# A fused attention and mixing block: another order of eight steps on TensorE, fewer waits, and the front's normalisation on ScalarE

**Profile.** One profiled execution on the slowest core, in us unless ns is written; L12 is line 12 of the kernel. 1 busy time (PEld: TensorE's weight loads), 2 busy tenths in 40 slices (PEclk: granted clock), 3 DMA queues, 4 the chain that ended last, 5 costly groups with the idle time before them and its releaser, 6 DMA issues.

```text
span 2948.6 us, 62085 instructions
## 1 busy us (share of the span) xinstructions
PE 2739.2 (93%) x22740; PEld 941.1 (32%) x22740; DVE 2573.0 (87%) x4830; ACT 2503.7 (85%) x2830; POOL 376.6 (13%) x754
## 2 busy tenths in 40 slices
PE   8898999999999999999999999999999999997998
PEld 5452222222222222222222222222222222224776
DVE  6777999999999999999999999999999999953773
ACT  5557999999999999999999999999999999994554
POOL 6661000000000000000000000000000000003551
PEclk9999999999999999999999999999999999998999
DMA  5542000000000000000000101010101010014431
GB/s 176 177 157 65 17 20 19 20 21 21 21 21 21 21 21 21 21 21 21 15 27 10 30 8 31 11 31 11 31 11 31 11 31 11 8 51 129 154 118 43
DMA packets 135283, 124.49 MB, mean 42 GB/s; under 512 B 49872, under 2 KB 117328, under 8 KB 134992
## 3 DMA queue, kind: packets, MB, share of 16 engines
q1 hardware_dynamic: 134992, 120.52, 13.4%
HBM read 72.75 MB, written 47.19 MB: 41 GB/s over the span
## 4 chain that ended last, share of the span: by engine, by line
PE 77%; DVE 7%; SPq 4%; DMA 4%; issue 4%; ACT 2%; POOL 1%; POOLq 0%; ACTq 0%; DVEq 0%
PE psum L1040 33%; PE psum L1003 17%; PE psum L954 16%; DVE a_mx L820 4%; PE psum L1063 4%; DMA a_qs<-q_parts 3%; PE psum L1459 3%; PE psum L968 2%; SPq L152 2%; PE psum L1489 1%; PE psum L1074 1%; ACT a_p L745 1%; SPq L157 1%; SPq L125 1%; DVE p_xn L899 1%
## 5 line engine op out<-in xcount | busy, mean ns | idle before, releaser
L820 DVE TENSOR_REDUCE a_mx<-psum 128x1 f32<-128x512 f32 x3096 | 1973.3, 686 | 153.1 <-PE psum L1003 114.3
L745 ACT ACTIVATE a_p<-psum 128x1024 f32<-128x1024 f32 x1366 | 1325.8, 1025 | 104.2 <-PE psum L954 84.4
L1003 PE MATMUL psum<-a_ks,a_qs 48*128 48x512 f16 x3596 | 697.2, 380 | 156.5 <-DVE a_mx L820 101.1
L1040 PE MATMUL psum<-a_p,a_vst 128*32 128x256 f32 (+1 forms) x8528 | 810.0, 452 | 0.2
L954 PE MATMUL psum<-a_qs,a_ks 50*128 50x512 f16 x4096 | 787.9, 383 | 5.2 <-ACT a_p L745 3.1
L745 ACT ACTIVATE p_x<-psum 128x1024 f32<-128x1024 f32 x682 | 666.8, 1025 | 50.5 <-PE psum L954 40.8
L1003 PEld LDWEIGHTS psum<-a_ks,a_qs 48*128 48x128 f16 x3596 | 213.2, 93 | 634.5 <-issue 535.9
L1040 PE MATMUL psum<-p_x,a_vst 128*32 128x256 f32 (+1 forms) x4272 | 404.1, 450 | 0.5 <-ACT p_x L745 0.5
L954 PEld LDWEIGHTS psum<-a_qs,a_ks 50*128 50x128 f16 x4096 | 202.6, 93 | 606.8 <-ACT a_p L745 243.6
L815 DVE CUSTOM_DVE_ANT_0 a_copied<-psum,a_copied 128x512 f32<-128x512 f32 x500 | 325.6, 689 | 42.6 <-PE psum L1003 22.1
L1040 PEld LDWEIGHTS psum<-a_p,a_vst 128*32 128x32 f32 x8528 | 167.8, 108 | 352.2 <-issue 331.8
(11 more groups left out here) (108 smaller groups left out, 1502.5 us busy)
## 6 DMA issues: line engine op xcount, KB each, us to landing
a_qs<-q_parts SPq DMA_DIRECT2D x384, 32.0 KB, 2.1
sums<-a_o SPq DMA_DIRECT2D x256, 34.0 KB
p_x<-x SPq DMA_DIRECT2D x16, 512.0 KB, 5.5
q_parts<-p_parts SPq DMA_DIRECT2D x16, 512.0 KB, 3.2
v_rows<-p_v SPq DMA_DIRECT2D x16, 512.0 KB, 2.7
k_parts<-p_parts SPq DMA_DIRECT2D x16, 512.0 KB, 3.9
a_ks<-k_parts SPq DMA_DIRECT2D x64, 128.0 KB
a_vin<-v_rows SPq DMA_DIRECT2D x64, 128.0 KB, 5.6
```

The source lines that it names most:

```text
L745: ac.activation(p_sb[n % WEIGHTS][:, 2 * pair:2 * pair + 2, :], psum[:, at:at + 2, :], ACT.Exp, scale=SCALE).then_inc(s_exp, 1)
L820: dve.tensor_reduce(peak, psum[:, bank(at), :], AX.X, ALU.max).then_inc(s_mx, 1)
L1003: te.matmul(psum[:, bank(slot(n, par)), :], qs[row:row + SR, pit % QRING, at:at + P], keys, start=True, stop=True).then_inc(s_sp, 1)
L1040: mm = te.matmul(psum[32 * g:32 * g + 32, O, at:at + width], v_st[:, c, g, :], p_sb[n % WEIGHTS][:, g, at:at + width], start=(c == 0), sto ...
```

**Timings so far.**

| | us | share of the span |
|---|---|---|
| median of three runs | 2947.71 (2947.38 to 2948.86) | |
| the profiled execution's own time | 2950.42 | |
| its span in the profile | 2948.6 | |
| TensorE busy | 2739.2 | 93% |
| VectorE busy | 2573.0 | 87% |
| ScalarE busy | 2503.7 | 85% |
| GpSimd busy | 376.6 | 13% |

**Task.**

```python
# x: (4, 2048, 256), 16 heads of 16 channels
def attention(x):                      # of the normalised x
    q, k, v = x @ Wq.T + bq, x @ Wk.T + bk, x @ Wv.T + bv        # split in heads
    logits = einsum('bhnd,bhmd->bhnm', q, k) * 4.0
    return merge(einsum('bhnm,bhmd->bhnd', softmax(logits), v)) @ Wo.T + bo
x = x + attention(layernorm(x))
x = x + ffn(layernorm(x))              # r * (relu(xk @ Wk.T)**2 @ Wv.T), r a sigmoid
```

**Change tried.** The order of the calls in a period is new. The larger packs are number 4 and 7 of a period instead of 3 and 12, the second copied difference is fill 11 instead of 5, and two `times_v` of a period are whole instead of three. Before the periods three fills are issued instead of four, and no packs instead of four. Waits that an earlier wait on the same path already covers are left out: VectorE's for the copy, TensorE's for loaded inputs in all but a period's first pack, and those of the second half of a `times_v`. The keys' stores are counted on a semaphore of their own, so that the first key loads wait for them alone, and the 48 early packs begin in block 6 instead of 5. The front's normalisation is done by ScalarE as `scale * x + offset`; VectorE computes the offsets.

```diff
-    LARGER = (3, 12)
-    COPY_AT = (0, 5)
-    EXPS_BEFORE = (0, 4)
+    LARGER = (4, 7)
+    COPY_AT = (0, 11)
+    EXPS_BEFORE = (0, 10)
...
-    TURN_AT = 8
-    FIRST_LEAD = QB + 1
-    LEADS = [5, 4] * 5 + [3]
+    TURN_AT = 14
+    FIRST_LEAD = QB + 2
+    LEADS = [4] + [5] * 8 + [4]
...
+        def keys_stored(eng, blk):
+            eng.wait_ge(s_wk[blk % 2], DMA * (blk // 2 + 2))
...
-                             parts[s][:, KH:2 * KH, :, :].rearrange("p h a t -> p (h a) t")).then_inc(s_wr[s], DMA)
+                             parts[s][:, KH:2 * KH, :, :].rearrange("p h a t -> p (h a) t")).then_inc(s_wk[s], DMA)
...
                 if blk == QB:
+                    for s in range(2):
+                        keys_stored(sp, QB - 2 + s)
+                if blk == QB + 1:
                     for s in range(2):
                         stored(sp, QB - 2 + s)
...
+            def normalise(blk):
+                ln.wait(ac, blk // 2, "offset")
+                if blk >= 2:
+                    pt.wait(ac, blk - 2, "turned1")
+                for t in range(TT):
+                    at = blk % 2 * TT + t
+                    an.done(ac.activation(xn[blk % 2][:, t, :], x_sb[blk % 4][:, t, :], ACT.Identity,
+                                          bias=work[:, 5, at:at + 1], scale=work[:, 2, at:at + 1]))
...
                 keep_v(blk, 1)
+                if blk + 2 < BLOCKS:
+                    normalise(blk + 2)
...
                     if is_larger(n):
-                        p = copy_of(n)
-                        dve.wait_ge(s_exp, copy_unit(p) + 1)
                         dve.wait_ge(s_sp, at + 1)
...
-                loaded(n)
+                if place(n)[1] == 0:
+                    loaded(n)
                 after(te, s_mx, slot(n, 1) + 1 - NRING)
...
-                te.wait_ge(s_exp, unit(n, 1) + 1)
-                te.wait_ge(s_vc, (it // QB) * CH + c + 1)
+                if half != 1:
+                    te.wait_ge(s_exp, unit(n, 1) + 1)
+                if half != 1 and it % QB == 0:
+                    te.wait_ge(s_vc, (it // QB) * CH + c + 1)
...
-            for n in range(4):
+            for n in range(3):
                 fill(n)
-            for n in range(4):
+            for n in range(0):
                 peaks(FULL * LEAD + n)
```

More of the change, by code:

```diff
@@ L44 @@
 SUMS = 6
-STORES = 4
+STORES = 3
 LOADS = 2
@@ L113, in __init__ @@
         self.s_unit = ctx.enter_context(nc.semaphore("a_s_unit"))
-        self.s_wr = [ctx.enter_context(nc.semaphore(f"p_s_wr{s}")) for s in range(2)]
+        self.s_wr, self.s_wk = ([ctx.enter_context(nc.semaphore(f"p_s_{n}{s}")) for s in range(2)]
+                                for n in ("wr", "wk"))
     def set_unit(self, pool, buf, par):
@@ L379, in stage_attend @@
         mv = sb("p_mv", [P, 2 * TT, 2], F32)
-        work = sb("p_work", [P, 5, 2 * TT], F32)
+        work = sb("p_work", [P, 6, 2 * TT], F32)
         s_w = sem("p_s_w")
@@ L386, in stage_attend @@
         s_x = [sem(f"p_s_x{s}") for s in range(4)]
-        s_wr = inputs.s_wr
+        s_wr, s_wk = inputs.s_wr, inputs.s_wk
         jobs = [("q", 0), ("q", 1), ("k", 0), ("k", 1)]
-        ln = Steps(sem("p_s_ln"), PAIR_STEPS)
+        ln = Steps(sem("p_s_ln"), PAIR_STEPS[:-2 * TT] + ["offset"])
+        an = Steps(sem("p_s_an"), [f"norm{t}" for t in range(TT)])
         pe = Steps(sem("p_s_pe"), [f"{n}{h}" for n, h in jobs] + ["v0", "v1"])
@@ L430, in after @@
                 eng.wait_ge(sem, value)
-        def norm_of(blk, t):
-            return f"norm{blk % 2 * TT + t}"
         def stored(eng, blk):
             eng.wait_ge(s_wr[blk % 2], DMA * (STORES * (blk // 2 + 1) + 1))
+            keys_stored(eng, blk)
+        def keys_stored(eng, blk):
+            eng.wait_ge(s_wk[blk % 2], DMA * (blk // 2 + 2))
         def place(n):
@@ L469, in larger_pack @@
             return first_pack(LEAD + p // 2) + LARGER[p % 2]
-        def copy_of(n):
-            period, k = place(n)
-            return 2 * (period - LEAD) + LARGER.index(k)
         def turns_before(fill):
@@ L587, in _ @@
                 sp.sem_inc(s_wr[s], DMA)
+                sp.sem_inc(s_wk[s], DMA)
             for blk in range(2):
@@ L597, in _ @@
                 if blk + 4 < BLOCKS:
-                    ln.wait(sp, blk // 2, norm_of(blk, TT - 1))
+                    an.wait(sp, blk, f"norm{TT - 1}")
                     load(blk + 4)
@@ L762, in _ @@
             av.start(ac)
+            an.start(ac)
             ac.wait_ge(s_w, DMA * 5)
@@ L765, in _ @@
                 ac.activation(w_sq[:, n, :, :], w_sb["qk"[n]][:, :, :], ACT.Square).then_inc(s_sq, 1)
+            normalise(0)
             keep_turned(0)
+            normalise(1)
             ac.wait_ge(s_gain, 13)
@@ L858, in gains @@
                 dve.tensor_tensor(scaled[:, :], bias[:, :], gain[:, :], ALU.mult).then_inc(s_gain, 1)
-            ve, half, y, square, z = (work[:, n, :] for n in range(5))
+            ve, half, y, square, z, offset = (work[:, n, :] for n in range(6))
             def statistics(blk):
@@ L877, in means @@
                 ln.wait(dve, pair, "shift")
+                if pair:
+                    an.wait(dve, 2 * pair - 1, f"norm{TT - 1}")
                 ln.done(dve.tensor_scalar(y.bitcast(I32), half.bitcast(I32), -1.0, RSQRT_SEED, ALU.mult, ALU.add))
@@ L892, in newton @@
                 ln.wait(dve, pair, last)
[L894 to L900, removed]
+                ln.done(dve.scalar_tensor_tensor(out=offset, in0=mv[:, :, 0], scalar=-1.0, in1=y, op0=ALU.mult,
+                                                 op1=ALU.mult))
             def lead(blk, n):
@@ L911, in _ @@
             newton(0)
-            normalise(0)
             gains()
-            normalise(1)
             for blk in range(0, BLOCKS, 2):
@@ L929, in _ @@
                 lead(blk, 4)
[L930 to L938, removed]
+                for at in range(5):
+                    lead(blk + 1, at)
             for n in range(FULL * LEAD, PACKS):
@@ L1049, in turned @@
                 for t in range(TT):
-                    ln.wait(te, blk // 2, norm_of(blk, t))
+                    an.wait(te, blk, f"norm{t}")
                     for h in range(KH):
@@ L1129, in _ @@
                     ahead.project_bias(te, psum[:, RING, 0:C])
+                fill(f + 3)
+                fill(f + 4)
+                peaks(n)
+                times_v(c)
+                peaks(n + 1)
+                fill(f + 5)
+                times_v(c + 1, 0)
+                peaks(n + 2)
+                fill(f + 6)
+                fill(f + 7)
+                times_v(c + 1, 1)
+                peaks(n + 3)
+                fill(f + 8)
+                times_v(c + 2, 0)
                 peaks(n + 4)
-                fill(f + 4)
+                fill(f + 9)
+                times_v(c + 2, 1)
+                fill(f + 10)
                 peaks(n + 5)
-                fill(f + 5)
-                times_v(c, 0)
+                times_v(c + 3, 0)
+                fill(f + 11)
                 peaks(n + 6)
-                fill(f + 6)
-                times_v(c, 1)
-                fill(f + 7)
+                fill(f + 12)
+                times_v(c + 3, 1)
+                fill(f + 13)
                 peaks(n + 7)
-                times_v(c + 1)
+                times_v(c + 4)
                 peaks(n + 8)
@@ L1143, in _ @@
                     turn((p + 1) // 2)
-                fill(f + 8)
-                times_v(c + 2, 0)
-                fill(f + 9)
+                fill(f + 14)
+                times_v(c + 5, 0)
                 peaks(n + 9)
-                times_v(c + 2, 1)
-                fill(f + 10)
+                fill(f + 15)
+                times_v(c + 5, 1)
+                fill(f + 16)
                 peaks(n + 10)
-                fill(f + 11)
-                times_v(c + 3, 0)
+                fill(f + 17)
+                times_v(c + 6, 0)
                 peaks(n + 11)
-                fill(f + 12)
-                times_v(c + 3, 1)
-                fill(f + 13)
+                fill(f + 18)
+                times_v(c + 6, 1)
+                fill(f + 19)
                 peaks(n + 12)
-                times_v(c + 4, 0)
-                fill(f + 14)
+                times_v(c + 7, 0)
+                fill(f + 20)
                 peaks(n + 13)
[L1161 to L1176, removed]
+                times_v(c + 7, 1)
 def stage_mix(nc, psum, inputs, out):
```

**Effect.** New time over old: 0.9704, so faster.

The changed kernel takes 2861.21 us (median of four runs, 2859.02 to 2861.58) against 2948.19 us for the kernel before on the same chip. The ratio is 0.9704, with a 95% interval of 0.9687 to 0.972: 87 us less.

The account below looks back on a forecast made before the run. The prediction took the loop to be held back by uneven pack spacing that starves VectorE. It summed 2947.7 - 5 - 5 - 37 = 2900 us (two stalls, then the loop) and said 2905 us, range 2865 to 2950 us.

Parts of the forecast that it names:

- The mechanism of the order: Loop: packs 1.54 us apart twice per period starve VectorE; in the new order no spacing should exceed about 1.34 us.
- the loop's term: Loop of 128 periods: new order with repeated waits left out saves 0.3 us per period, 37 us over 125 periods.
- The first stall: Front, at 83 us: TensorE's 5.46 us wait for queries and keys; separate store count and later first pack save about 5 us.
- The second stall: Loop start, at 245.77 us: ScalarE idles 5.27 us while TensorE issues four packs; issuing none saves about 5 us.
- Moving the normalisation is nearly neutral: Front: moving the normalisation to ScalarE changes little, since TensorE is busy there almost throughout; no term in the sum.
- The feared way to slower: Loop: ScalarE and TensorE wait for each other, a period grows 0.2 us, about 2963 us; chance of slower 0.17.

**Why the kernel is 87 us faster, and where the prediction went wrong.**

The main cause is the loop of 128 periods: between ScalarE's first copied difference and the last value product it shortened by 83.6 us, a period from 18.99 to 18.35 us. Two parts of the change share that. The new order of the calls alone (the changed kernel with all repeated waits put back) shortened the loop by 52.1 us, a period to 18.58 us. The waits left out alone (in the kernel before) made the kernel 47.2 us faster, a period 18.60 us. Together they give less than their sum, since each takes away part of what the other does.

- **The mechanism of the order was right in part.** The prediction said that uneven spacing of the packs starves VectorE, since three ring banks hold little ahead, and that the old 1.54 us spacing, twice per period, is what the new order removes. With one value product made whole again in the new order, which puts two packs that far apart by the order, the kernel took 2910.7 us, 49 us more, though TensorE had less to do; VectorE's waiting for packs rose from 0.11 to 0.49 us per period. So the order of the calls costs what the prediction said it costs, waiting. That VectorE is the starved engine isn't shown: the same edit moved two score tiles apart, and ScalarE's waiting rose by 0.44 us per period. Nor was it isolated that this spacing alone made up the old order's loss.
- **The failed step is the size of the loop's term: "With the repeated waits left out I estimate 0.3 us per period, over 125 periods 37 us".** It was 0.64 us per period, 80 us; the order alone brought 0.40 us. The prediction gives no working for the 0.3 us. The idle time that it names before it is VectorE's waiting for TensorE, 12.4 us of 500, 0.47 us per period, and that idle time understated the loss. With the waits out of the old order VectorE waited 0.91 us per period for packs, in a shorter period. TensorE's own idle time was left out of the sum, 30.4 us before packs in the same 500 us, 20.0 us of it waiting for VectorE. From 400 to 2,400 us TensorE's idle time fell from 1.16 to 0.10 us per period and its busy time rose from 17.83 to 18.25 us: that difference is the 0.64 us.
- **The waits were under-costed.** The prediction gave them no term of their own. All of them together cost 33 us in the new order and 47 us in the old one. TensorE's alone cost 19.7 us of the 33; VectorE's alone cost nothing (2860.1 us), but 13 us beside TensorE's. In these runs a wait that another wait already covers cost time on the engine that paces the loop, and cost none on the one with slack as long as the other kept its pace.
- **The first stall: mechanism right, term too small, and mixed with another.** The prediction gave 5 us for TensorE's wait of 5.46 us at 83 us, for queries and keys whose loads were held until all earlier stores had landed. With the normalisation on VectorE as before, the front's other changes moved the loop's start from 236.72 to 228.37 us, 8.35 us. The difference fits what followed the stall: behind it the granted clock was 0.65 of full speed on average, and the next two groups of four projection matmuls took 3.78 and 2.93 us instead of 1.98 us. 5.46 + 1.80 + 0.95 are 8.2 us.
- **The second stall, packs before the loop: most of it came.** The prediction gave 5 us for ScalarE's idle time of 5.27 us near 240 us, while TensorE issued four packs. ScalarE's idle time in the first 25 us of its loop fell from 8.2 to 3.8 us, 4.4 us; it still idles 2.13 and 0.96 us there, now waiting for TensorE between value products and packs. 125 periods at 0.64 us are 80 us of the loop's 83.6 us, which leaves about 4 us for this start and the last three periods together.
- **"Moving the normalisation is nearly neutral" was wrong.** With it put back on VectorE the kernel took 2857.2 us, 4 us less. The prediction looked at TensorE's busy time and not at ScalarE's place in the front: its normalisation now stands between the copy of one block's values and the next block's projected parts, and TensorE's projections wait for those parts (nine times, 4.8 us, against one wait of 0.2 us with the normalisation on VectorE). ScalarE itself idles there for VectorE's offsets (7.1 us in five waits).
- **The feared way to slower did not come.** The prediction feared that ScalarE and TensorE would wait for each other more, with the copies closer to their larger packs and one more product split. ScalarE's idle time before its exponentials that waits for TensorE fell from 24.9 to 16.8 us in 500 us (both destination tiles together).

**What to carry to other kernels.**

Where three engines run a loop in step through a few banks, read the distance between successive hand-offs on the issuing engine, to each engine that it feeds, and not its busy share alone: the kernel with less TensorE work and one value product whole was 49 us slower. Don't size such a loss by the idle time of one engine, since lateness of the engines hides in one another; the old order showed 0.46 us of VectorE's waiting per period with the repeated waits in and 0.91 us with them out. Add up the idle time of the engine that is nearest to full: TensorE's 1.16 us per period were the room there was, and 0.64 us of it came out as time. Drop waits that an earlier wait in the same program already covers, first on the engine that sets the pace, and before moving work to another engine look at which of that engine's results stand behind it in its order.

**What the runs showed of the hardware.**

**A stall cost more than its length.** TensorE stood still from 77.7 to 83.2 us in the kernel before, waiting for transfers. The windows view of that kernel, with the granted clock behind the five busy times:

```profile
78.00:83.00 5.00, 0.00 (x0) 0.00 (x0) 0.00 (x0) 1.24 (x2) 1.48 (x2) 0.95 0.63 206
83.00:92.00 9.00, 8.84 (x16) 3.40 (x16) 3.87 (x8) 2.89 (x4) 1.40 (x2) 0.65 0.69 219
```

The clock behind it is 0.65 of full speed on average, a mixture of its two levels of 1.2 and 2.4 GHz, and four matmuls of a projection took 3.78 us at first and 1.98 us once it had risen:

```profile
83.69 3.78 PE L1063 MATMUL psum<-p_xnT,p_wq 128*128 128x512 f32 x4
...
90.44 1.98 PE L1063 MATMUL psum<-p_xnT,p_wk 128*128 128x512 f32 x4
```

In the kernel with the same stores and loads as the changed one and the normalisation on VectorE the clock is 1.00 in both stretches:

```profile
78.00:83.00 5.00, 5.00 (x14) 2.21 (x13) 0.00 (x0) 4.10 (x7) 2.90 (x4) 1.00 0.76 263
83.00:92.00 9.00, 9.00 (x36) 5.60 (x35) 2.60 (x6) 5.79 (x10) 7.94 (x9) 1.00 1.01 321
```

The Trainium skill, "TensorE: Matmul & The Clock Gate", section "HAM oscillation — how this bites in real kernels", says that a wait for DMA can throttle the engine so that the next stretch of matmuls starts cold. The rows above agree: 5.46 us of waiting, then 3.78 us for what takes 1.98 us.

**Waits that an earlier wait covers can take time.** About 44 of them per period on TensorE, put back in the new order, made the kernel 19.7 us slower; a pack behind a copied difference moved from 0.28 to 0.37 us after it. VectorE's wait alone, put back in the new order, cost the kernel nothing, but raised the idle time before larger packs from 15.6 to 32.5 us (218 packs). In single rows the second larger pack's first reduction starts 0.52 us after its pack with the wait (1516.68 and 1517.20) and 0.42 us without (1515.45 and 1515.87). The profile ends 26.3 us of the 32.5 with TensorE's packs, so how much of it is the wait's own price isn't shown. The Trainium skill, "Perfetto Trace Analysis", section "Identifying Dependency Chains", notes that an instruction that waits on multiple engines may get separate instructions inserted ahead of it that hold the additional waits. The traces don't show such instructions; they show only the later starts.
